# A rotation with one product and one backwards addition, a three-stage sigmoid and a re-ordered timetable, in a two-batch sparse-attention block on one Trainium2 core

## The chip, the cores and the metric

The program runs on one core of one Trainium2 chip. The metric is the device time of one execution in microseconds (us). The kernel before was timed in three runs: 612.03, 618.89 and 615.24 us, median 615.24 us. A fourth execution was profiled; all rows below come from it.

The engines of a core each work through their own list of instructions in order: PE (TensorE, matrix products and transposes), DVE (VectorE), ACT (ScalarE), POOL (GpSimd) and SP (SyncE, here only a queue that issues transfers). They meet through semaphores.

## The reference

Two sequences of 1024 tokens, 128 features, pass through a half-weighted feed-forward part, an attention with selected keys, and a second half-weighted feed-forward part:

```
def _pope(x, angles):
    cos, sin = (jnp.cos(angles), jnp.sin(angles))
    mu1, mu2 = jnp.split(jax.nn.softplus(x), 2, axis=-1)
    return jnp.concatenate([mu1 * cos - mu2 * sin, mu1 * sin + mu2 * cos], axis=-1)
...
    s_i = jax.nn.relu(jnp.einsum('bthd,bsd->bths', q_i, k_i))
    I = jnp.einsum('bths,h->bts', s_i, idx_w)
    I = jnp.where(local[None], jnp.inf, I)
    I = jnp.where(causal[None], -jnp.inf, I)
    _, idx = jax.lax.top_k(I, kk)                          # kk = 96
...
    kr_sel = (x @ W_kr)[bi, idx]
    key_r = _pope(kr_sel, angles_k[None, None, :, :])      # angle by rank in the list
...
    h = jax.nn.silu(gate) * up                             # feed-forward part
...
x = x + 0.5 * ffn(layernorm(x)); x = x + attn(layernorm(x)); x = x + 0.5 * ffn(layernorm(x))
```

64 of the 96 selected keys are the local window; the other 32 are picked by the index scores. There are 8 heads with 64 content features (held as 32 latent ones) and 32 rotated features.

## The kernel before

**Tiles.** The 2 x 1024 tokens are 16 tiles of 128 (tiles 0 to 7 are the first sequence). A tile goes through: layer norm, gate and up products, sigmoid, down product (parts norm1, gate1, act1, hid1, sum1); a second norm and the projections (statm, normm, proj); key rows (krow), written to a table in HBM by SP; index scores against all earlier keys of its sequence (index0 to index3); four rounds of "eight largest" on DVE (pick0 to pick3), the last of which leaves a transposed list of positions, `idxT`; query rotation (rope0, rope1); then four quarters of attention (key, score, turn, value); and the second feed-forward part (mix, norm2, gate2, act2, hid2, sum2).

**Gathers.** For most quarters POOL fetches the picked rows from the table, 8 indirect transfers a quarter, 376 in all, one instruction each (L621). For tile n it first waits for the table's rows of that tile, then for its list, then for the attention of tile n-4 (its buffer). The quarters of the early tiles (0, 1, 2 and 8 to 11), 13 in all, called hot, don't use POOL: SP sends the list to HBM and spreads it over all partitions (`spread_picks`, L589 to L604), DVE compares it with the key numbers (L1104), and PE multiplies the result with split key rows.

**SP's queue.** SP issues in a fixed order. `spread_picks` of a tile waits at L597 until DVE has made the comparisons of the hot tile before it, since they read the same buffer. The table rows of tile 11 stand directly behind the spread of tile 10.

**The order.** `TIMETABLE` gives each part of each tile a place on each engine; `run_parts` sorts them. Between places nothing is dynamic. `WARM` says how many unneeded 128x128 transposes PE does at each `warm` place (L1412).

**The lines of the change.** A softplus is max(x, 0) + ln(1 + exp(-|x|)); ACT makes Abs, Exp and Ln, DVE adds max(x, 0). For a rotation of (a, b) DVE first lays out four halves a, b, b, a, multiplies them by cos, cos, -sin, sin and adds the first pair to the second. For a tile's key row the three pieces of (a, b, b, a) are written at L941, the product is L948 and the sum L952; for queries L1031, L1046 and L1048; for gathered keys the three products read the gathered row directly, L1067 to L1069, and the sum is L1072. The sigmoid of a gate is exp(min(x, 0) - ln(1 + exp(-|x|))): ACT's `gate` makes Abs (L687), Exp (L689), Ln (L691), DVE's `log_sigmoid` the difference (L910), ACT's `sigmoid` the last Exp (L697), and DVE's `hidden` the products (L917, L919).

## Time and profile before

| | |
|---|---|
| median of three runs | 615.24 us (612.03 to 618.89) |
| the profiled execution | 618.48 us |
| its span, first to last instruction | 616.6 us |
| mean granted PE clock | 0.935 of full speed |
| busy: PE, DVE, ACT, POOL | 532.6, 491.1, 432.2, 370.3 us |

Busy times are sums over an engine's instructions. The time of the execution is 1.9 us longer than its span, for what lies around the instructions. A matrix product's end is modelled, so PE's figure is not PE at its peak, and part of it are the unneeded transposes. An average over the span hides that the stages have different limits; the rows below therefore come with the stretch in which they lie. In a row of a timeline, the number in brackets at the end is how long the engine sat idle before the instruction, and what ended that.

### The profile page before, as it was taken

What the parts mean: (1) busy time and instruction counts of PE and PEld (TensorE: products, weight loads), DVE (VectorE), ACT (ScalarE), POOL (GpSimd) and SP (SyncE); (2) the same over time, 40 slices, a digit from 0 to 9 for tenths busy, and PEclk for the clock granted to TensorE, in tenths of its full rate; (3) what the DMA queues carried; (4) which work ended last, traced back from release to release, by engine and by line L of the source; (5) the groups of instructions that cost most, each with busy time, mean ns of one, the idle gap of its engine ahead of it and who ended that gap; (6) DMA issues with size and microseconds to landing.
All of it is one profiled execution on the core that took longest, in us unless ns stands there. A gap on an engine that the chain in (4) does not pass through costs nothing.

```text
span 616.6 us, 19950 instructions
## 1 busy us (share of the span) xinstructions
PE 532.6 (86%) x7585; PEld 408.2 (66%) x7585; DVE 491.1 (80%) x1639; ACT 432.2 (70%) x1370; POOL 370.3 (60%) x380
## 2 busy tenths in 40 slices
PE   6988997988978889788989899999796799689896
PEld 5677766675856667666776677686663676567675
DVE  2489999997969849996789999999985979955542
ACT  5376896768494774797887877868685578579771
POOL 0000677777777777777775712777777767777400
PEclk9599996999899989797899899999997799889999
DMA  5212313111111111134142102311111111111100
GB/s 148 59 38 72 92 28 97 30 29 27 30 29 31 27 33 26 32 65 101 29 116 78 28 10 78 105 29 27 33 28 33 26 25 35 28 33 33 24 8 9
DMA packets 32878, 27.92 MB, mean 45 GB/s; under 512 B 16656, under 2 KB 22416, under 8 KB 32784
## 3 DMA queue, kind: packets, MB, share of 16 engines
q0 software_dynamic: 12032, 12.34, 8.8%
q1 hardware_dynamic: 20064, 14.04, 8.3%
q8 instruction: 61, 1.00, 0.7%
q10 hardware_dynamic: 688, 0.27, 0.2%
q14 instruction: 33, 0.27, 0.1%
HBM read 24.93 MB, written 1.69 MB: 43 GB/s over the span
## 4 chain that ended last, share of the span: by engine, by line
DVE 28%; POOL 24%; PE 20%; issue 14%; ACT 10%; DMA 2%; SPq 1%; DVEq 0%; ACTq 0%; POOLq 0%
POOL gath L621 24%; DVE idx L1003 4%; DVE top L1001 4%; DVE isc L1008 3%; PE ps_f L1227 3%; DVE isc L967 3%; PE ps_f L1233 2%; PE ps_f L1402 2%; PE ps_i L1261 2%; DVE sm L1119 2%; DMA gath<-key_table,idxT 1%; DVE q_rot L1046 1%; ACT pr L811 1%; PE ps_ss L1387 1%; ACT qT L774 1%
## 5 line engine op out<-in xcount | busy, mean ns | idle before, releaser
L621 POOL DMA_INDIRECT gath<-key_table,idxT x376 | 370.1, 984 | 208.2 <-issue 119.4
L1261 PE MATMUL ps_i<-kiT,qiT 128*128 128x512 f32 (+5 forms) x192 | 72.4, 495 | 11.3 <-DVE rows L941 7.4
L811 ACT ACTIVATE pr<-sm,nmx 128x208 f32<-128x208 f32 x128 | 58.8, 464 | 10.6 <-DVE nmx L1119 9.9
L820 ACT ACTIVATE pr<-pr,rden 128x208 f32<-128x208 f32 x128 | 52.6, 463 | 15.4 <-DVE rden L1129 15.3
L774 ACT COPY qT<-ps_i 64x256 f32<-64x256 f32 x128 | 46.7, 365 | 15.4 <-PE ps_i L1286 14.1
L1261 PEld LDWEIGHTS ps_i<-kiT,qiT 128*128 128x128 f32 x192 | 31.0, 196 | 36.2 <-DVE rows L941 14.5
L1412 PE MATMUL ps_tp<-cst 128*128 128x128 f32 x354 | 52.3, 291 | 2.7 <-DMA cst<-in_shape_constants 2.7
L733 ACT ACTIVATE pos_s<-ps_i 128x512 f32<-128x512 f32 (+5 forms) x96 | 41.9, 453 | 16.1 <-PE ps_i L1261 14.8
L1119 DVE CUSTOM_DVE_ANT_0 sm<-ps_ss,cst 128x208 f32<-128x208 f32 x128 | 42.6, 368 | 9.8 <-PE ps_ss L1352 8.8
L792 ACT COPY kT<-ps_tk 128x512 f32<-128x512 f32 x64 | 37.3, 583 | 17.9 <-PE ps_ss L1352 15.0
L1412 PE MATMUL ps_f<-cst 128*128 128x128 f32 x361 | 49.1, 279 | 0.0
L967 DVE SCALAR_TENSOR_TENSOR isc<-pos_s,iw_b,isc 128x512 f32<-128x512 f32 (+5 forms) x72 | 41.4, 575 | 6.5 <-ACT pos_s L733 2.9
L1412 PEld LDWEIGHTS ps_tp<-cst 128*128 128x128 f32 x354 | 42.2, 149 | 6.0 <-DMA cst<-in_shape_constants 2.7
L1314 PE MATMUL ps_tk<-cst,gath 128*128 128x128 f32 x256 | 42.2, 290 | 3.1 <-ACT kT L792 1.6
L1001 DVE MAX8 top<-isc 128x8 f32<-128x96 f32 (+7 forms) x64 | 44.2, 690 | 0.1
L1003 DVE FIND_INDEX8 idx<-top,isc 128x8 uint32<-128x96 f32 (+7 forms) x64 | 44.1, 689 | 0.0
L1412 PEld LDWEIGHTS ps_f<-cst 128*128 128x128 f32 x361 | 40.4, 142 | 2.7 <-issue 2.2
L1347 PE MATMUL ps_ss<-keysT,qT 64*128 64x80 f32 x256 | 30.3, 312 | 12.1 <-DVE oT L1137 11.3
L1387 PEld LDWEIGHTS ps_ss<-prTw,c_win 80*32 80x32 f32 x1024 | 19.2, 111 | 32.0 <-issue 17.3
L1347 PEld LDWEIGHTS ps_ss<-keysT,qT 64*128 64x128 f32 x256 | 21.1, 194 | 27.5 <-issue 23.1
L1233 PE MATMUL ps_f<-wdT,hid 128*128 128x128 f32 x192 | 33.0, 316 | 7.0 <-DVE hid L919 6.8
L1387 PE MATMUL ps_ss<-prTw,c_win 80*32 80x32 f32 x1024 | 25.9, 203 | 15.1 <-DVE nmx L1119 12.0
(161 smaller groups left out, 1298.7 us busy)
## 6 DMA issues: line engine op xcount, KB each, us to landing
early<-picks_scratch SPq DMA_DIRECT2D x8, 1024.0 KB, 6.3
gath<-key_table,idxT POOLq DMA_INDIRECT x376, 2.4
gath<-key_table SPq DMA_DIRECT2D x8, 128.0 KB
out<-xs SPq DMA_DIRECT2D x64, 16.0 KB
cst<-in_shape_constants SPq DMA_DIRECT2D x1, 596.0 KB, 4.3
xs<-in_L_attn_x SPq DMA_DIRECT2D x4, 128.0 KB, 3.1
key_table<-rows SPq DMA_DIRECT2D x16, 32.0 KB, 1.5
xs<-in_L_attn_x SPq DMA_DIRECT2D x4, 80.0 KB, 2.3
```

The costliest lines, as they stand in the source:

```text
L621: pool.indirect_dma_start(gath[:, n % RING, slot(g), :], None, table[0:(n + 1) * P, :], bass.IndirectOffsetOnAxis(ap=idxT[:, n % RING, g:g ...
L774: last = nc.scalar.copy(qT[par * KD:(par + 1) * KD, r, v, :, :, e, :], src[:, par])
L811: last = nc.scalar.activation(pr[:, k % 2, q, :], sm[:, k % 2, q, :], ACT.Exp, bias=nmx[:, k % 2, q:q + 1], scale=-1.0, accum_out=den[:, k ...
L820: last = nc.scalar.activation(pr[:, k % 2, q, :], pr[:, k % 2, q, :], ACT.Copy, scale=rden[:, k % 2, q:q + 1])
L967: ins = nc.vector.scalar_tensor_tensor(dst, pos_s[:, h, a:a + w], iw_b[:, h:h + 1], dst, ALU.mult, ALU.add)
L1001: nc.vector.max(top8[:, e], isc[:, 0:w]).then_inc(R["top"], 1)
L1003: last = nc.vector.max_index(idx[:, n % 2, e], top8[:, e], isc[:, 0:w]).then_inc(R["topi"], 1)
L1119: last = nc.vector.tensor_tensor_reduce(sm[:, k % 2, q, :], ps_s[q][:, 0:SW], m, -SCALE, 3.0e38, ALU.add, ALU.min, nmx[:, k % 2, q:q + 1])
L1261: nc.tensor.matmul(ps_i[1 - e][:, 0:w], qiT[:, h, :], kiT[:, b, a:a + w], start=True, stop=True).then_inc(R["iscore"], 1)
L1347: nc.tensor.matmul(ps_s[q][:, SC:SW], qT[half, r, 1, d].rearrange("k g e f -> k (g e f)"), keysT[half, r, a:a + WIN], start=True, stop=True)
L1387: last = nc.tensor.matmul(ps_s[q][g * DC:(g + 1) * DC, OUT:OUT + GROUP * NH], keys, weights, start=(part == 0), stop=(part == 1), skip_gro ...
L1412: nc.tensor.transpose(unread, ident, ident)
```

## The change

It does five things.

1. **Rotation.** The four halves become two: (a, b) is multiplied once by a table of (cos, cos) and (sin, -sin), the operand being read twice through a stride of zero, and the second product is added with its halves read in backward order (`[::-1]`). The laid-out copies (b, a) go: two of three instructions at L941 and at L1031, and two of three at L1067 to L1069. The semaphore `rows_all` goes with them; its waiters wait for `rows_mu`.
2. **Sigmoid.** x is clamped at -80 by DVE, reading PSUM; then ACT makes Exp(-x), Ln(1 + .) and Exp(-.), one after the other. The Abs on ACT, the difference on DVE and the separate ACT part `act1`/`act2` go. DVE's part `act1`/`act2` is now the clamp, ahead of ACT's work instead of in its middle.
3. **Timetable.** All engines' places are rewritten, POOL's order and the number of gathers stay.
4. **WARM.** 93 entries with 700 transposes instead of 99 with 721.
5. Buffers shrink to the new shapes. The position lists remain 32-bit.

```
-                nc.scalar.activation(f_abs[:, :], ps_f1[:, 0:HID], ACT.Abs).then_inc(R["ab" + k], 1)
-                nc.scalar.activation(f_abs[:, :], f_abs[:, :], ACT.Exp, scale=-1.0).then_inc(R["ex" + k], 1)
+                act.wait_ge(R["cl" + k], n + 1)
+                nc.scalar.activation(f_cl[:, :], f_cl[:, :], ACT.Exp, scale=-1.0).then_inc(R["ex" + k], 1)
                 act.wait_ge(R["ex" + k], n + 1)
-                nc.scalar.activation(f_ln[:, :], f_abs[:, :], ACT.Ln, bias=1.0).then_inc(R["ln" + k], 1)
-            def sigmoid(k):
-                    act.wait_ge(R["lsig" + k], n + 1)
-                    nc.scalar.activation(f_sig[:, :], f_sig[:, :], ACT.Exp).then_inc(R["sig" + k], 1)
+                nc.scalar.activation(f_ln[:, :], f_cl[:, :], ACT.Ln, bias=1.0).then_inc(R["ln" + k], 1)
+                act.wait_ge(R["ln" + k], n + 1)
+                nc.scalar.activation(f_sig[:, :], f_ln[:, :], ACT.Exp, scale=-1.0).then_inc(R["sig" + k], 1)
...
-                    dve.wait_ge(R["ln" + k], n + 1)
-                    nc.vector.scalar_tensor_tensor(f_sig[:, :], ps_f1[:, 0:HID], 0.0, f_ln[:, :],
-                                                   ALU.min, ALU.subtract).then_inc(R["lsig" + k], 1)
+                    dve.wait_ge(R["gu" + k], n + 1)
+                    nc.vector.tensor_scalar(f_cl[:, :], ps_f1[:, 0:HID], LOWEST, None, ALU.max).then_inc(R["cl" + k], 1)
...
-                for dst, a in ((0, 0), (DR, HALF), (DR + HALF, 0)):
-                    w = DR if dst == 0 else HALF
-                    nc.vector.scalar_tensor_tensor(q_mu[:, :, dst:dst + w], q[:, :, DC + a:DC + a + w], 0.0,
-                                                   q_ln[:, :, a:a + w], ALU.max, ALU.add).then_inc(R["q_mud"], 1)
+                nc.vector.scalar_tensor_tensor(q_mu[:, :, :], q[:, :, DC:KD], 0.0, q_ln[:, :, :], ALU.max, ALU.add).then_inc(R["q_mud"], 1)
...
+                tr = trig[:, RANKS, :, :].rearrange("p (o a e) f -> p o a (e f)", o=1, a=2).to_broadcast([P, 2 * GROUP, 2, DR])
+                mu = gath[:, r, gs, DC:KD].rearrange("p g (o d) -> p g o d", o=1).to_broadcast([P, 2 * GROUP, 2, DR])
-                nc.vector.tensor_tensor(g_rot[:, :, 0:DR], mu, tr[:, :, 0:DR], ALU.mult)
-                nc.vector.tensor_tensor(g_rot[:, :, DR:DR + HALF], mu[:, :, HALF:DR], tr[:, :, DR:DR + HALF], ALU.mult)
-                nc.vector.tensor_tensor(g_rot[:, :, DR + HALF:2 * DR], mu[:, :, 0:HALF], tr[:, :, DR + HALF:2 * DR],
-                                        ALU.mult).then_inc(R["g_rm"], 1)
+                nc.vector.tensor_tensor(g_rot[:, :, :, :], mu, tr, ALU.mult).then_inc(R["g_rm"], 1)
-                nc.vector.tensor_tensor(gath[:, r, gs, DC:KD], g_rot[:, :, 0:DR], g_rot[:, :, DR:2 * DR],
+                c, s = [g_rot[:, :, k, :].rearrange("p g (e f) -> p g e f", e=2) for k in range(2)]
+                nc.vector.tensor_tensor(gath[:, r, gs, DC:KD].rearrange("p g (e f) -> p g e f", e=2), c, s[:, :, ::-1, :],
                                         ALU.add).then_inc(R["g_done"], 1)
...
-        "hot": [(59, 60, 85, 101, 113, 306, 307, 380, 382, 406, 422, 425, 462)],
+        "hot": [(58, 60, 81, 87, 108, 311, 322, 379, 384, 409, 426, 429, 462)],
```

Three places show what the new timetable does. The first is DVE before the comparison of tile 9's last hot quarter (`hot`, the one that opens SP's spread of tile 10). Before (q_mu and q_rot are the query rotation of tile 11, statsm the norm of tile 12):

```order
L1031 SCALAR_TENSOR_TENSOR q_mu<-ps_i,q_ln 128x8x32
L1031 SCALAR_TENSOR_TENSOR q_mu<-ps_i,q_ln 128x8x16 x2
L1046 TENSOR_TENSOR q_rot<-q_mu,trig 128x512
L1048 TENSOR_TENSOR qrow<-q_rot 128x8x32
L926 SCALAR_TENSOR_TENSOR xs<-ps_f,xs 128x128
L1046 TENSOR_TENSOR q_rot<-q_mu,trig 128x512
L1048 TENSOR_TENSOR qrow<-q_rot 128x8x32
L889 BN_STATS statsm<-xs 128x6
L891 BN_AGGR mvm<-statsm 128x2
L1104 TENSOR_SCALAR hot<-early,cst 128x1024 x2
L899 TENSOR_SCALAR xnm<-xs,mvm,rstdm 128x128
L1129 RECIPROCAL rden<-den 128x2 x2
```

And after:

```order
L1015 SCALAR_TENSOR_TENSOR q_mu<-ps_i,q_ln 128x256
L1030 TENSOR_TENSOR q_rot<-q_mu,trig 128x512
L1033 TENSOR_TENSOR qrow<-q_rot 128x8x32
L1112 RECIPROCAL rden<-den 128x2
L1030 TENSOR_TENSOR q_rot<-q_mu,trig 128x512
L1033 TENSOR_TENSOR qrow<-q_rot 128x8x32
L1120 COPY oT<-ps_ss 128x2x8x4
L1087 TENSOR_SCALAR hot<-early,cst 128x1024 x2
L891 TENSOR_SCALAR xnm<-xs,mvm,rstdm 128x128
```

Two reciprocals and one copy of an attention result (oT) of tile 8 now stand ahead of the comparison instead of behind it.

The second is DVE before the first comparison of tile 8, which needs the spread of tile 8's list. Before:

```order
L899 TENSOR_SCALAR xn<-xs,mv,rstd 128x128
L1148 SCALAR_TENSOR_TENSOR xs<-ps_f,xs 128x128
L889 BN_STATS stats<-xs 128x6
L891 BN_AGGR mv<-stats 128x2
L1129 RECIPROCAL rden<-den 128x2
L1137 COPY oT<-ps_ss 128x2x8x4
L1119 ISA sm,nmx<-ps_ss,cst 128x208
L1119 ISA nmx 128x1
L1119 ISA sm,nmx<-ps_ss,cst 128x208
L1119 ISA nmx 128x1
L1104 TENSOR_SCALAR hot<-early,cst 128x1024 x2
L941 SCALAR_TENSOR_TENSOR rows<-ps_i,k_ln 128x32
```

And after:

```order
L1052 TENSOR_TENSOR g_rot<-gath,trig 128x512
L1055 TENSOR_TENSOR gath<-g_rot 128x8x32
L908 TENSOR_TENSOR f_gu<-ps_f,f_sig 128x384
L910 TENSOR_TENSOR hid<-ps_f,f_gu 128x384
L917 SCALAR_TENSOR_TENSOR xs<-ps_f,xs 128x128
L881 BN_STATS statsm<-xs 128x6
L883 BN_AGGR mvm<-statsm 128x2
L1112 RECIPROCAL rden<-den 128x2
L1087 TENSOR_SCALAR hot<-early,cst 128x1024
L930 SCALAR_TENSOR_TENSOR rows<-ps_i,k_ln 128x32
```

The second comparison of tile 8 (it was the x2) now follows later, behind key rows and split rows, and a gate's products (f_gu, hid) stand ahead of the first.

The third is ACT at its end, the gates of tiles 14 and 15. Before:

```order
L687 ACTIVATE f_abs<-ps_f 128x384
L689 ACTIVATE f_abs<-f_abs 128x384
L691 ACTIVATE f_ln<-f_abs 128x384
L820 ACTIVATE pr<-pr,rden 128x208 x2
L697 ACTIVATE f_sig<-f_sig 128x384
```

And after:

```order
L685 ACTIVATE f_cl<-f_cl 128x384
L687 ACTIVATE f_ln<-f_cl 128x384
L689 ACTIVATE f_sig<-f_ln 128x384
L812 ACTIVATE pr<-pr,rden 128x208 x2
```

A gate is one visit to ACT instead of two.

## Rows read from the trace of the kernel before

**Rows 1.** Busy time in one stretch (PE, PEld, DVE, ACT, POOL; clock, DMA share, GB/s).
```profile
218.00:375.00 157.00, 139.16 (x2017) 108.24 (x2015) 133.53 (x468) 118.26 (x384) 102.90 (x105) 0.91 0.20 51
```

**Rows 2.** POOL's timeline: its first gather, the three behind a gap, its last.
```profile
64.20 1.10 POOL L621 DMA_INDIRECT gath<-key_table,idxT  x1 [63.76 <-DVE idxT L1019]
...
337.28 0.94 POOL L621 DMA_INDIRECT gath<-key_table,idxT  x1 [5.36 <-issue]
381.47 0.94 POOL L621 DMA_INDIRECT gath<-key_table,idxT  x1 [23.81 <-DMA key_table<-rows]
498.18 0.94 POOL L621 DMA_INDIRECT gath<-key_table,idxT  x1 [1.91 <-issue]
577.86 0.94 POOL L621 DMA_INDIRECT gath<-key_table,idxT  x1 [0.30 <-issue]
```

**Rows 3.** DVE's timeline: lists of tiles 11, 14 and 15 leave.
```profile
368.69 0.18 DVE L1023 TENSOR_SCALAR idxT<-idxT 128x32 uint32<-128x32 uint32 x1
497.26 0.18 DVE L1023 TENSOR_SCALAR idxT<-idxT 128x32 uint32<-128x32 uint32 x1
533.22 0.18 DVE L1023 TENSOR_SCALAR idxT<-idxT 128x32 uint32<-128x32 uint32 x1
```

**Rows 4.** DVE's timeline: key rows of tile 11, tile 9's last comparison.
```profile
351.67 0.33 DVE L941 SCALAR_TENSOR_TENSOR rows<-ps_i,k_ln 128x32 f32<-128x32 f32 x3
373.00 1.40 DVE L1104 TENSOR_SCALAR hot<-early,cst 128x1024 bf16<-128x1024 uint32 x2
```

**Rows 5.** SP's timeline: tile 10's spread, tile 11's key rows behind it.
```profile
374.48 0.37 SPq L604 DMA_DIRECT2D early<-picks_scratch  x1
374.96 1.28 SPq L568 DMA_DIRECT2D key_table<-rows  x1
```

**Rows 6.** DVE's timeline: a gathered key, first product and sum; later, a wait for gathers.
```profile
46.76 0.42 DVE L1067 TENSOR_TENSOR g_rot<-gath,trig 128x256 f32<-128x256 f32 x1
...
47.61 0.42 DVE L1072 TENSOR_TENSOR gath<-g_rot 128x256 f32<-128x256 f32 x1
...
220.38 0.42 DVE L1067 TENSOR_TENSOR g_rot<-gath,trig 128x256 f32<-128x256 f32 x1 [2.49 <-DMA gath<-key_table,idxT]
```

**Rows 7.** DVE's timeline: key rows, then a query rotation.
```profile
34.67 0.35 DVE L941 SCALAR_TENSOR_TENSOR rows<-ps_i,k_ln 128x32 f32<-128x32 f32 x3
...
40.95 0.81 DVE L1031 SCALAR_TENSOR_TENSOR q_mu<-ps_i,q_ln 128x256 f32<-128x256 f32 x3
41.79 0.69 DVE L1046 TENSOR_TENSOR q_rot<-q_mu,trig 128x512 f32<-128x512 f32 x1
```

**Rows 8.** DVE by line and shape, whole span: busy us, mean ns, idle before.
```profile
L1031 DVE SCALAR_TENSOR_TENSOR q_mu<-ps_i,q_ln 128x256 f32<-128x256 f32 x16 | 6.6, 410 | 0.0
L941 DVE SCALAR_TENSOR_TENSOR rows<-ps_i,k_ln 128x32 f32<-128x32 f32 x16 | 3.0, 189 | 6.0 <-ACT k_ln L723 5.8
L910 DVE SCALAR_TENSOR_TENSOR f_sig<-ps_f,f_ln 128x384 f32<-128x384 f32 x32 | 17.6, 549 | 15.3 <-ACT f_ln L691 15.3
L851 DVE TENSOR_SCALAR early<-wg_i 128x384 f32<-128x384 int32 x1 | 0.4, 352 | 0.0
```

**Rows 9.** DVE by line in 218 to 375 us (same columns).
```profile
L1072 DVE TENSOR_TENSOR gath<-g_rot 128x256 f32<-128x256 f32 x16 | 6.9, 428 | 0.6
L910 DVE SCALAR_TENSOR_TENSOR f_sig<-ps_f,f_ln 128x384 f32<-128x384 f32 x9 | 4.9, 548 | 2.8 <-ACT f_ln L691 2.8
L1031 DVE SCALAR_TENSOR_TENSOR q_mu<-ps_i,q_ln 128x128 f32<-128x128 f32 (+1 forms) x15 | 4.0, 322 | 0.0
L941 DVE SCALAR_TENSOR_TENSOR rows<-ps_i,k_ln 128x16 f32<-128x16 f32 (+1 forms) x15 | 1.7, 171 | 2.8 <-ACT k_ln L723 2.8
```

**Rows 10.** The chain that ended last, at the last gate (start, us).
```profile
608.13 0.50 ACT f_abs L687
...
610.35 0.53 ACT f_sig L697
...
610.91 0.57 DVE f_gu L917
```

More of the change, by code:

```diff
@@ L481, in macaron_block @@
         k_ln = sb("k_ln", [P, DR])
[L482 to L483 removed]
+        rows = sb("rows", [P, RING, KD])
+        k_rot = sb("k_rot", [P, 2, DR])
         krow = sb("krow", [P, 2, KD])
@@ L831, in turn @@
                                ps_tp[0:WIN, 2 * SC:512]).then_inc(R["prT_done"], 1)
-            run_parts("ACT", {"stat1": lambda n: stat("1", n), "norm1": turned("1"), "gate1": gate("1"), "act1": sigmoid("1"),
+            run_parts("ACT", {"stat1": lambda n: stat("1", n), "norm1": turned("1"), "gate1": gate("1"),
                        "statm": lambda n: stat("m", n), "normm": turned("m"), "proj": proj,
```

179 lines of the change are left out of this document (85 added, 94 removed), and 125 rows, old and new, of the table TIMETABLE.

## The prediction

> **What bounds the kernel now.** I read the busy shares first, then POOL's timeline, then what opens each of its gaps, and last the chain that ended last. PE is busiest on average, but that decides nothing. POOL issues 376 gathers, the first at 64.2 us and the last ending at 578.8 us [rows 2]. Three times it sits idle for longer than the usual 0.30 us: 5.36, 23.81 and 1.91 us, 30.2 us beyond that 0.30. The other 514.6 - 30.2 = 484.4 us are 1.29 us a gather, back to back. So the span is 64.2 (until the first list) + 484.4 (gathers) + 30.2 (gaps) + 37.8 (tail, 578.8 to 616.6). The change leaves the gathers alone. It can gain only in the other three terms, 132 us together, and a DVE instruction is worth something only where DVE opens one of them.
>
> The large gap is tile 11's. Its list was ready at 368.9 us [rows 3] and its key rows at 352.0 us [rows 4]. But SP issued those rows only at 374.96 us, behind the spread of tile 10, which went out at 374.48 us [rows 5], as soon as DVE had ended tile 9's last comparison at 374.4 us [rows 4]. They landed near 381 us. So DVE's progress to that comparison sets the gap. Between 218 and 375 us DVE is busy 133.5 of 157 us, PE 139.2 [rows 1]. Before 218 us it is the other way round: at 220.4 us DVE had been waiting 2.49 us for a gather [rows 6], so DVE time saved between 64 and 218 us is returned as waiting.
>
> **The change, part by part.** DVE instructions overlap a little, so I cost them from start to start, not by their means.
>
> *Gathered key, 64 times.* Three products take from 46.76 to 47.61 us, 0.85 us [rows 6]. One product of 512 elements, with an operand repeated by a zero stride as here, takes 0.69 us [rows 7], with 0.03 us to the next 0.72. Saved 0.13 us. (The three means would promise 0.29 us; the overlap has already taken half.) The sum stays at 0.42 us if reading backwards is free. No row shows a backward read. The two ends are free, and one more cycle an element: 256 elements more cost 0.69 - 0.42 = 0.27 us [rows 6, 7]. I take free, since the same elements are read, only from another start, and keep 0.27 us for the range. The Trainium skill (SBUF — State Buffer, the note on cachelines in its part on ports) has the penalty begin where fewer than two elements of a 16-byte line are used; the runs here are 16 elements, so by it the sum is unchanged too; no row shows it.
>
> *Query rotation, 16 times.* Three instructions 0.81 us [rows 7] become one of 0.41 us [rows 8]: saved 0.40 us. *Key rows, 16 times.* 0.35 us [rows 7] become 0.19 us [rows 8]: saved 0.16 us. PE's second index product and SP's table rows wait for the one instead of three; that is the same 0.16 us.
>
> *Clamp for difference, 32 times.* DVE's 0.55 us [rows 8] become a one-source operation on the same 384 elements in PSUM. Its ends are 0.35 us (a one-source operation on 384 elements in SBUF) and 0.55 us (the difference, from PSUM) [rows 8]. I take 0.55 us, the row with the same source, so DVE saves nothing. The Trainium skill (VectorE: DVE Perf Modes, "Why PSUM operands drop a tier") says that fp32 from PSUM runs at one element a cycle, which is the 0.55 us; by the other end DVE would save 0.2 us a gate more, 1.8 us over the nine gates of 218 to 375 us.
>
> *Sigmoid on ACT, 32 times.* One pass of 0.50 us goes, and one handing over. Exposed, a gate runs from 608.13 to 610.91 us, 2.78 us, until DVE's product starts [rows 10]; now 0.57 + 3 x 0.53 + 4 x 0.02 = 2.24 us. Saved 0.54 us where exposed. ACT's 16 us of busy time otherwise lie beside DVE and POOL.
>
> *PE:* 21 fewer unneeded transposes; I cost them at nothing. PE waits for others in every stretch; if it didn't, they would gain a little.
>
> *Order.* Two reciprocals and one copy now stand ahead of tile 9's last comparison, some 0.5 us. Ahead of tile 8's first comparison there is no longer much slack, but I find about the same DVE work between the list and it as before.
>
> **The sum on the path.**
> - To the first list: tiles 0 and 1 have two query rotations, two quarters of known keys, two key rows: 0.80 + 0.26 + 0.32 = 1.4 us, and one exposed gate, 0.5 us: 1.9 us. POOL carries it unchanged to 218 us.
> - 218 to 375 us: 16 keys, 15 / 3 = 5 query rotations and 5 key rows [rows 9]: 2.1 + 2.0 + 0.8 = 4.9 us. DVE also waited 2.8 us for Ln of a gate and 2.8 us for Ln of key rows [rows 9]; the first gets earlier work in front, and I take half of it, 1.4 us. Less 0.5 us for the order: 5.8 us. Tile 11's gathers then start at 381.5 - 1.9 - 5.8 = 373.8 us.
> - Tile 14's gap of 1.91 us closes: at the rate of the stretch before (4.9 us in 157) DVE saves 3.8 us more by 497 us, so its list comes at 497.4 - 11.5 = 485.9 us, when POOL is free only at 496.3 - 7.7 = 488.6 us. 1.6 us.
> - Tail: the last gate fully, another in part, a key: 1.0 us.
>
> In all 1.9 + 5.8 + 1.6 + 1.0 = 10.3 us. The span becomes 606.3 us and the profiled execution's 618.48 us 608.2 us. That execution lies 3.2 us above the median of the runs shown, so against 615.24 us I predict **604.9 us**, 1.7% less. By the upper end for the backward read, the keys lose 0.14 us instead of winning 0.13, query rotations (two sums) lose 0.14, and the stretch 218 to 375 us changes from -5.8 to +1 us: about 613 us.
>
> What is late next: the first gap (tile 10's) may close, but that gives nothing by itself, as tile 11 starts when its rows come. After tile 14 it is tile 15's list, out at 533.4 us [rows 3]; its 32 gathers end with the last at 578.8 us, so they begin 32 x 1.25 us earlier (0.94 + 0.31 for an undisturbed one [rows 2]), at 538.8 us. This slack of 5.4 us stays, since DVE's list moves by 11.5 us and more, and POOL by 9.3 us.
>
> **The rivals.**
> 1. *More than the arithmetic.* In 218 to 375 us DVE idles 157 - 133.5 = 23.5 us [rows 1]. If the new order takes half of that out, tile 11's gap nearly closes: 10 us more, about 595 us. For it: two thirds of the idle are small waits for PE and ACT, which a better order can cover. Against: the order is nearly the old one, with moves of a few places, and SP's queue keeps the rows of tile 11 behind the spread.
> 2. *PE is the bound.* It is busy 139.2 of 157 us in the stretch [rows 1]. If DVE only waits longer for PE, the 5.8 us are lost, and with them the 1.6 us of tile 14: 612.3 us. Against: part of PE's busy time are unneeded transposes, which are there because PE has time.
> 3. *The wait moves in front of DVE's products (slower).* DVE used to wait for Ln, 15.3 us in all [rows 8], with one ACT pass still to come, then 0.53 us before the products. Now three passes lie between its clamp and its products. Where DVE comes to the products early, it waits up to two passes more, 1.06 us, and everything behind it on DVE waits too, the comparisons and lists included. Over 4 + 9 gates to 375 us and 6 more to tile 14's list that is 20 us against the 10.3 us saved: about 615 us + 10 = 625 us. It decides from 0.55 us a gate on. Against: nearly everywhere the new order puts a round of picks or a key between clamp and products, 1 us and more, often 2 to 3.
> 4. *The backward read costs.* 613 us, as above; on its own it doesn't make the kernel slower than before.
>
> **How the numbers follow.** Within 1% of 615.24 us (609.1 to 621.4 us) a measurement of this kernel can't tell a change from none. Forecast 0.50, own range 599 to 610 us (half of the mid-stretch term either way, the clamp's lower end, 3 us for the runs' own spread). More than the arithmetic 0.18, PE the bound 0.16, the backward read 0.07, the moved wait 0.09. The range reaches from 593 us (rival 1) to 614 us (rivals 2 and 4) and leaves out the moved wait and a part of rival 1. Faster by over 1%: nearly all of the forecast (0.48), rival 1 (0.18), 0.03 of the rest, 0.69. Slower by over 1%: 0.07. The same: 0.24.
>
> **What would show it.** The keys' product at 0.69 us and their sum at 0.42 us; the clamp at 0.55 us (0.35 if I am wrong). POOL's first gather near 62 us, 376 gathers at 1.29 us each, a gap before tile 11 of about 16 us (tile 10's closed or below 5 us), none before tile 14. SP still issuing tile 11's rows directly behind tile 10's spread, near 367 us. The prediction is wrong if the gap before tile 11 stays above 22 us or is below 10 us, if DVE waits in front of its products for more than 5 us in all, or if another list comes later than POOL does.

## The result, and the profile of the changed kernel

The changed kernel takes **610.69 us** (median of 18 runs, 608.44 to 615.05) against 615.84 us of the kernel before beside it (18 runs); the ratio is 0.9938, 95% interval 0.991 to 0.9966. Twice more, on other occasions, it took 608.90 us (ratio 0.988, 0.9826 to 0.9933) and 610.48 us (0.9931, 0.9892 to 0.997). So it gains some 4 to 7 us, not the 10.3 us forecast. The profiled execution took 610.22 us, its span 608.4 us.

The stretch before tile 11, same columns as [rows 1]:

```profile
218.00:374.00 156.00, 137.25 (x2151) 107.77 (x2150) 132.23 (x428) 117.86 (x388) 102.79 (x105) 0.96 0.23 58
```

POOL's timeline, the gathers that answer to [rows 2]:

```profile
63.88 1.24 POOL L619 DMA_INDIRECT gath<-key_table,idxT  x1 [63.43 <-DVE idxT L1005]
...
333.03 0.95 POOL L619 DMA_INDIRECT gath<-key_table,idxT  x1 [0.74 <-issue]
374.21 0.94 POOL L619 DMA_INDIRECT gath<-key_table,idxT  x1 [21.30 <-DMA key_table<-rows]
490.08 0.94 POOL L619 DMA_INDIRECT gath<-key_table,idxT  x1 [1.00 <-issue]
572.34 0.94 POOL L619 DMA_INDIRECT gath<-key_table,idxT  x1 [0.30 <-issue]
```

SP's timeline, as [rows 5]:

```profile
367.27 0.37 SPq L602 DMA_DIRECT2D early<-picks_scratch  x1
367.74 0.45 SPq L566 DMA_DIRECT2D key_table<-rows  x1
```

Tile 10's gap is nearly closed, tile 11's is 21.3 us, and its key rows still leave directly behind tile 10's spread. That spread waits for tile 9's last comparison, which ends at 367.20 us (before at 374.40 us). From 218 us to that end, the kernel before first, then the changed one (same columns as [rows 1]):

```profile
218.00:374.40 156.40, 138.56 (x2002) 107.65 (x2000) 132.95 (x465) 118.03 (x383) 102.90 (x105) 0.91 0.20 51
218.00:367.20 149.20, 131.12 (x2012) 102.77 (x2010) 125.79 (x405) 111.51 (x365) 102.79 (x105) 0.95 0.22 53
```

DVE is busy 7.2 us less and the stretch is 7.2 us shorter, so DVE's idle time in it is unchanged (23.4 us in both). But the last gather ends only 5.5 us earlier than before (573.3 for 578.8 us), although tile 11 starts 7.3 us earlier: something is given back between tile 11 and the end.

DVE by line and shape over the whole span (busy us, mean ns, idle before), as [rows 8]:

```profile
L1052 DVE TENSOR_TENSOR g_rot<-gath,trig 128x512 f32<-128x512 f32 x64 | 44.0, 687 | 13.6 <-DMA gath<-key_table,idxT 13.1
L1055 DVE TENSOR_TENSOR gath<-g_rot 128x256 f32<-128x256 f32 x64 | 27.3, 426 | 2.2
L908 DVE TENSOR_TENSOR f_gu<-ps_f,f_sig 128x384 f32<-128x384 f32 x32 | 17.7, 553 | 7.9 <-ACT f_sig L689 7.8
L902 DVE TENSOR_SCALAR f_cl<-ps_f 128x384 f32<-128x384 f32 x32 | 17.7, 552 | 14.5 <-PE ps_f L1210 14.3
```

The row of the kernel before that answers to the third, from the same view:

```profile
L917 DVE TENSOR_TENSOR f_gu<-ps_f,f_sig 128x384 f32<-128x384 f32 x32 | 17.6, 549 | 1.9 <-ACT f_sig L697 1.6
```

The arithmetic is what was forecast: product 0.69, sum 0.43 (426 ns, 427 before over the whole span), clamp 0.55 us. DVE's busy time falls from 491.1 to 475.2 us. The wait in front of f_gu grew from 1.9 to 7.9 us.

An exposed gate in the tail, from ACT's and DVE's timelines, answers to [rows 10]:

```profile
601.08 0.52 ACT L685 ACTIVATE f_cl<-f_cl 128x384 f32<-128x384 f32 x1 [2.29 <-DVE f_cl L902]
601.63 0.53 ACT L687 ACTIVATE f_ln<-f_cl 128x384 f32<-128x384 f32 x1
602.19 0.53 ACT L689 ACTIVATE f_sig<-f_ln 128x384 f32<-128x384 f32 x1
```

```profile
600.49 0.56 DVE L902 TENSOR_SCALAR f_cl<-ps_f 128x384 f32<-128x384 f32 x1 [2.38 <-PE ps_f L1210]
602.75 0.56 DVE L908 TENSOR_TENSOR f_gu<-ps_f,f_sig 128x384 f32<-128x384 f32 x1 [1.70 <-ACT f_sig L689]
```

From 600.49 to 602.75 us it is 2.26 us; forecast were 2.24, before 2.78.

One thing has to be known before starts are compared. The profiled executions of one and the same kernel begin in two ways, told apart by PE's granted clock in 16 to 28 us (the third number from the end). The kernel before, its first profile and its second:

```profile
16.00:28.00 12.00, 11.57 (x93) 6.49 (x94) 7.25 (x23) 4.92 (x17) 0.00 (x0) 0.56 0.26 72
16.00:28.00 12.00, 11.81 (x97) 7.05 (x98) 6.34 (x19) 3.82 (x12) 0.00 (x0) 1.00 0.28 72
```

With 0.56 its first gather starts at 64.2 us, with 1.00 at 66.5 us. All profiles of this case fall on one side or the other, 0.52 to 0.60 or 1.00, and wherever a kernel was profiled on both sides, the first gather comes later with 1.00. Why a higher granted clock goes with a later start is open. The table below marks the sides as l (lower) and h (higher).

### The profile page after: what moved, and what is told of

Its sections match the earlier page's. It is cut to its first block, busy times and chain, and to the rows that moved or that the text cites. A ratio compares the mean times of both kernels' runs of the same rounds, so it can differ in the third digit from the quotient of the medians.

```text
span 608.4 us, 19684 instructions
## 1 busy us (share of the span) xinstructions
PE 531.3 (87%) x7564; PEld 405.9 (67%) x7564; DVE 475.2 (78%) x1447; ACT 419.5 (69%) x1338; POOL 373.2 (61%) x380
## 4 chain that ended last, share of the span: by engine, by line
POOL 33%; PE 27%; DVE 16%; issue 14%; ACT 7%; DMA 2%; SPq 0%; DVEq 0%; POOLq 0%; ACTq 0%
POOL gath L619 33%; PE ps_f L1210 4%; PE ps_i L1244 3%; DVE idx L989 2%; PE ps_f L1385 2%; DVE top L987 2%; PE ps_f L1216 2%; DVE isc L994 2%; DMA gath<-key_table,idxT 2%; PE ps_tk L1314 2%; DVE isc L953 2%; PE ps_ss L1330 2%; PE ps_ss L1335 1%; PE ps_ss L1370 1%; PE ps_tk L1297 1%
## 5 line engine op out<-in xcount | busy, mean ns | idle before, releaser
L1395 PE MATMUL ps_f<-cst 128*128 128x128 f32 x441 | 59.8, 281 | 0.0
L1052 DVE TENSOR_TENSOR g_rot<-gath,trig 128x512 f32<-128x512 f32 x64 | 44.0, 687 | 13.6 <-DMA gath<-key_table,idxT 13.1
L1395 PEld LDWEIGHTS ps_f<-cst 128*128 128x128 f32 x441 | 50.0, 143 | 3.1 <-issue 2.6
L1395 PE MATMUL ps_tp<-cst 128*128 128x128 f32 x254 | 38.9, 294 | 2.7 <-DMA cst<-in_shape_constants 2.7
L1216 PEld LDWEIGHTS ps_f<-wdT,hid 128*128 128x128 f32 x192 | 27.9, 216 | 18.6 <-DVE hid L910 16.9
L1330 PE MATMUL ps_ss<-keysT,qT 64*128 64x80 f32 x256 | 30.8, 316 | 10.3 <-DVE oT L1120 8.8
L1347 PE MATMUL ps_tp<-cst,pr 128*128 128x128 f32 x128 | 34.7, 297 | 3.5 <-ACT pr L812 3.0
```

The lines of the kernel that those rows point to most:

```text
L1216: last = nc.tensor.matmul(ps_f2[:, HID:512], hid[:, c, :], wdT[:, c, :], start=(c == 0), stop=(c == HC - 1))
L1330: nc.tensor.matmul(ps_s[q][:, SC:SW], qT[half, r, 1, d].rearrange("k g e f -> k (g e f)"), keysT[half, r, a:a + WIN], start=True, stop=True)
L1395: nc.tensor.transpose(unread, ident, ident)
```

## The experiments

All times beside each other were taken with the kernel before on the same chip, whose median was 615.38, 616.91, 616.61, 615.85 and 615.67 us in the five sets (experiments 1 to 4, 5 to 8, 9 to 12, 13 to 16, 17 and 18). "First", "tile 11" and "end" are the start of the first gather, the start of tile 11's and the end of the last, in us, from POOL's timeline (l and h at "first" as said above); "long" counts the gathers (of 376) of more than 1.2 us.

| kernel | median | ratio to before | first | tile 11 | end | mean gather | long |
|---|---|---|---|---|---|---|---|
| before (two profiles) | | 1 | 64.2 l, 66.5 h | 381.5, 382.9 | 578.8, 579.4 | 0.983, 0.982 | 20, 19 |
| changed (three) | 610.69, 608.90, 610.48 | 0.9938, 0.988, 0.9931 | 63.9 h, 63.9 h, 63.2 l | 374.2, 374.8, 374.8 | 573.3, 573.4, 573.9 | 0.991, 0.986, 0.994 | 34, 29, 36 |
| rot_old (two) | 612.61, 613.59 | 0.9968, 0.9957 | 63.7 l, 65.9 h | 377.9, 380.0 | 574.6, 576.5 | 0.996, 0.993 | 29, 28 |
| rot_old_keys2 | 612.85 | 0.9956 | 64.3 l | 376.3 | 572.8 | 0.983 | 13 |
| both_old | 618.87 | 1.0073 | 65.8 h | 383.7 | 580.8 | 0.992 | 31 |
| early | 610.49 | 0.991 | 65.9 l | 377.2 | 575.4 | 0.988 | 30 |
| start2 | 610.02 | 0.990 | 61.6 l | 373.1 | 572.1 | 0.992 | 35 |
| order_oldrot (two) | 607.12, 607.99 | 0.9835, 0.9888 | 64.2 l, 63.0 l | 376.0, 373.2 | 572.5, 570.4 | 0.985, 0.987 | 23, 22 |
| after_sp | 605.92 | 0.9823 | 63.8 h | 363.8 | 569.2 | 0.997 | 38 |
| keys3 (two) | 605.97, 605.03 | 0.9869, 0.9839 | 64.0 h, 62.7 l | 374.3, 372.8 | 569.1, 567.4 | 0.983, 0.981 | 15, 19 |
| keys3_best | 600.40 | 0.9772 | 63.9 h | 361.4 | 564.7 | 0.985 | 19 |
| keys2_best | 598.97 | 0.9742 | 62.6 l | 360.1 | 562.4 | 0.981 | 16 |

An undisturbed gather takes 0.944 us. The next table sums what the gathers took beyond that, up to tile 10, where tile 11's gap can absorb it, and from tile 11 on, where no large gap follows:

| kernel | beyond 0.944 us, up to tile 10 | the same from tile 11 on | long ones from tile 11 on |
|---|---|---|---|
| before (two profiles) | 8.6, 8.0 us | 6.1, 6.3 us | 7, 8 |
| changed (three) | 8.9, 7.9, 10.0 | 8.6, 8.2, 8.7 | 17, 16, 17 |
| keys3 (two) | 9.7, 9.2 | 5.0, 4.9 | 3, 6 |
| rot_old (two) | 12.5, 11.8 | 7.0, 6.8 | 9, 9 |
| rot_old_keys2 | 8.2 | 6.4 | 6 |

**1. Rotation alone, on the old order.** The old timetable, WARM and sigmoid, with the new rotation:

```
- TIMETABLE, WARM of the change          + TIMETABLE, WARM of before
- clamped(k); gate(k) with three passes  + log_sigmoid(k); gate(k), sigmoid(k) of before
```

> Only the rotation is changed; sigmoid, order of the parts and WARM are those of the kernel before. Theory A (DVE's arithmetic opens tile 11's gap and the first list, as in the prediction): first gather 1.2 to 1.4 us earlier, tile 11's gathers 5 to 6 us earlier, time 0.9% below the kernel before (ratio 0.989 to 0.993). Theory B (the saved instructions are returned as waits, and what the changed kernel won comes from the new order): ratio 0.997 to 1.001, tile 11's gathers less than 2 us earlier.

Measured: 612.61 us, ratio 0.9968 (0.9938 to 0.9997). The rotation alone is worth 2.8 us, between the two theories: tile 11 starts 3.6 us earlier, where theory A wanted 5 to 6 and theory B less than 2. Its gathers are longer (0.996 us, 29 long ones, before 20).

**2. Rotation and sigmoid, on the old order.** DVE's clamp stands where its difference stood, ACT's three passes where the sigmoid's last pass stood:

```
- TIMETABLE, WARM of the change    + those of before; "gate1": old row of "act1", "gate2": old row of "act2"
```

> Rotation and sigmoid changed, every part left at its old place (the clamp where the difference stood, ACT's three passes together where its last Exp stood), old WARM. Theory A, that the three passes behind the clamp cost where DVE comes to the products early: slower than the rotation alone by 0.5 to 2% (ratio to before 0.995 to 1.01), DVE waiting over 10 us in front of f_gu. Theory B, that the sigmoid is free or a gain at any order: within 0.2% of the rotation alone, waits in front of f_gu below 5 us.

Measured: 618.87 us, ratio 1.0073 (1.0041 to 1.0105), 6.3 us above rot_old. The wait in front of f_gu, rot_old's row first, then both_old's (same columns as above):

```profile
L916 DVE TENSOR_TENSOR f_gu<-ps_f,f_sig 128x384 f32<-128x384 f32 x32 | 17.6, 550 | 2.2 <-ACT f_sig L696 2.0
```

```profile
L908 DVE TENSOR_TENSOR f_gu<-ps_f,f_sig 128x384 f32<-128x384 f32 x32 | 17.8, 555 | 14.7 <-ACT f_sig L689 14.4
```

This is rival 3, the moved wait, at the old places: 12.5 us more of waiting, 6.3 us of time, as theory A had it. In the new order the wait is 7.9 us.

**3. The changed kernel again.** No edit.

> The changed kernel once more, for its ratio on this chip and a second trace. If the 3 us more that its 376 gathers took in its first trace belong to the change, they are there again (mean gather above 0.990 us, against 0.984 before). If they are chance, the mean differs from 0.992 by as much as the kernels do. Ratio expected 0.992 to 0.996.

Measured: 608.90 us, ratio 0.988, a little below the 0.992 to 0.996 expected, though its interval reaches to 0.9933. No gather starts more than 1.1 us away from its place in the first profile. The mean gather is 0.9865 us: still longer than before's 0.983, but below the 0.990 that the expectation had asked for.

**4. The first clamp earlier (early).** DVE: act1 of tile 0 ahead of the trigonometric tables; ACT: gate1 of tile 0 ahead of latent, gate1 of tile 1 ahead of normm of tile 0; PE: hid1 of tile 0 ahead of norm1 of tile 1:

```
-  ACT "latent": [(4,)],  "gate1": [(6, 14, ...)],  "normm": [(13, ...)]
+  ACT "latent": [(5,)],  "gate1": [(4, 13, ...)],  "normm": [(14, ...)]
```

> The changed kernel with tile 0's clamp moved on DVE ahead of the sine tables (where DVE waits for the constants until 16.6 us), ACT's three passes of tile 0 ahead of the copies of the latent weights, and tile 0's down product, sum and norm in the old order. Theory A (the new order of the start puts three ACT passes behind DVE's wait for the constants and so loses 1.5 to 2 us of the first list): first gather 1.5 to 2.2 us before that of the changed kernel (63.88 us), that is about 62 us, and the time 0.2 to 0.35% below it. Theory B (the start is bound by the transfer of the constants or by PE): first gather within 0.4 us of 63.88.

Measured: 610.49 us, ratio 0.991 (0.9873 to 0.9947); the first gather came at 65.9 us, not at 62. On the same side of the start (l) the changed kernel's came at 63.2 us. The three passes of tile 1's gate now stood in front of the copy of xnTm on which tile 0's projections wait. A missed expectation that led to experiment 7.

**5. The old rotation in the new order (order_oldrot).** The change's timetable, WARM and sigmoid, before's rotation:

```
- one product of 512, one sum read backwards     + three products, one sum (keys, queries)
- one instruction for q_mu and one for rows      + three and three
```

> The changed kernel (new order, sigmoid in three stages) with the rotation of before: three products for gathered keys and queries, three instructions for key rows and query logs. Theory: the shorter rotation is worth in the new order what it was worth alone in the old one, 2.8 us, so about 612 to 613 us here, tile 11's gathers 2 to 3 us later than 374.2 us. Rival A, the prediction's sum: the rotation was 1.4 us of the first list, 4.9 us up to tile 11 and 1 us of tile 14, so 616 us or more. Rival B: the new order has slack for the rotation, and its time is that of the changed kernel within 1 us.

Measured: 607.12 us (0.9835, 0.98 to 0.9869). The changed kernel wasn't run beside it, but 607.12 us lies 1.8 us and more below each of its three medians, which all three theories excluded. Either the new rotation is worth nothing in the new order or it costs.

**6. SP's order (after_sp).** Tile 11's key rows ahead of tile 10's spread:

```
-  SP "krow": [(0, 2, 4, 6, 7, 8, 9, 12, 14, 17, 20, 22, 24, ...)], "spread": [(1, 3, 5, 16, 18, 21, 23)]
+  SP "krow": [(0, 2, 4, 6, 7, 8, 9, 12, 14, 17, 20, 21, 24, ...)], "spread": [(1, 3, 5, 16, 18, 22, 23)]
```

> The changed kernel with SP issuing tile 11's key rows ahead of tile 10's spread of picks. Theory (SP's queue keeps tile 11 waiting, DVE the rest): tile 11's gathers start at its list, about 362 us instead of 374 us, its gap falls from 21 to 8 us, but tile 14's list comes from DVE at 489 us as before, so its gap grows to about 10 us and the whole gains at most 2 us. Rival: POOL alone bounds the rest, the lists of tiles 12 to 15 have slack or come earlier too, and the kernel gains 8 to 12 us. Second rival: the rows are not ready earlier and nothing moves.

Measured: 605.92 us (0.9823, 0.9785 to 0.9861). SP's timeline:

```profile
345.32 0.35 SPq L566 DMA_DIRECT2D key_table<-rows  x1
...
368.56 0.37 SPq L602 DMA_DIRECT2D early<-picks_scratch  x1
```

The rows leave 22 us earlier, tile 11 starts at 363.8 us. Its list, not its rows, now opens it, and tile 12's list the next gap, as POOL shows:

```profile
402.81 0.94 POOL L619 DMA_INDIRECT gath<-key_table,idxT  x1 [7.15 <-issue]
```

So 10.4 us of earlier start became 3 to 5 us of time by the medians (4 to 5 us by the spans). The theory's bound of 2 us was too low: it put the next gap at tile 14, but tile 14's list came 4 us earlier too. The rival's 8 to 12 us were too high.

**7. A better start (start2).** As experiment 4, but ACT's passes for tile 1 stay behind normm of tile 0 (gate1 `(4, 14, ...)`, normm `(13, ...)`).

> The changed kernel with DVE's first clamp ahead of the trigonometric tables and ACT's three passes for it ahead of the latent weights; the second tile's passes stay where the change has them. Theory (the first clamp is late because DVE stands at the tables until 16.6 us): first gather near 62 us instead of 63.9 us, and up to 1.5 us less in all, since DVE returns the rest as waiting before 218 us. Rival: the first list is set by a later wait for the second tile's gate, the first gather stays at 63.9 us, and the time is that of the changed kernel within 1 us.

Measured: 610.02 us (0.990, 0.986 to 0.9941). The first gather comes at 61.6 us, 2.3 us before that of the changed kernel's first profile, but the two lie on different sides of the start. On its own side (l) the changed kernel has 63.2 us, and 62.6 and 62.1 us in the traces of experiments 8 and 13, which are this kernel up to the last tile. That leaves 0.5 to 1.6 us, and by the medians no gain is resolved.

**8. Gathers beside one kind of DVE instruction (gathers_alone).** Behind the last tile, 16 gathers in each of six phases:

```
+ PHASES = (("none", 0), ("psum_one", 30), ("psum_two", 30), ("one", 60), ("half", 60), ("two", 36))
+ nc.vector.tensor_scalar(o, m_a[:, :], 1.5, None, ALU.mult)          # "one": SBUF, 512 elements
+ nc.vector.tensor_tensor(o, m_a[:, :], m_b[:, :], ALU.mult)          # "two": two SBUF operands
+ nc.vector.tensor_tensor(o, ps_f2[:, 0:512], m_b[:, :], ALU.mult)    # "psum_two": PSUM and SBUF
```

> The changed kernel, and behind its last tile six phases of 16 gathers each on POOL, while DVE does nothing, or repeats one instruction of 512 elements: a one-source product from PSUM, a product of PSUM and SBUF, a one-source product from SBUF, a one-source comparison from SBUF into bf16, a product of two SBUF operands. Theory (a gather is lengthened only while DVE reads in a mode that uses both of its SBUF ports): 0.94 us a gather in the first three phases, 1.0 to 1.2 us in the others. Rival A: only two SBUF operands lengthen it. Rival B: the long gathers have to do with DMA traffic, and all six phases are alike. The phases add some 130 us to the time, which says nothing.

Measured: POOL's timeline, one gather each with DVE idle, beside the PSUM products (30 one-source, then 30 with an SBUF operand), and beside the one-source SBUF product and the comparison:

```profile
605.55 0.94 POOL L635 DMA_INDIRECT gath<-key_table,idxT  x1 [0.30 <-issue]
...
634.73 0.94 POOL L635 DMA_INDIRECT gath<-key_table,idxT  x1 [0.30 <-issue]
...
647.58 0.94 POOL L635 DMA_INDIRECT gath<-key_table,idxT  x1 [1.93 <-DVE m_c L1165]
...
677.53 1.09 POOL L635 DMA_INDIRECT gath<-key_table,idxT  x1 [0.30 <-issue]
...
701.28 1.09 POOL L635 DMA_INDIRECT gath<-key_table,idxT  x1 [0.30 <-issue]
```

DVE's timeline of the first PSUM phase:

```profile
625.75 14.44 DVE L1178 TENSOR_SCALAR m_c<-ps_f 128x512 f32<-128x512 f32 x24
```

An instruction with a source in PSUM leaves the gather at 0.94 us, also where its second source is in SBUF; one with a single source in SBUF makes it 1.09 us, every one of them once it runs. Its step 1.09 + 0.30 = 1.39 us is four DVE intervals of 0.35 us (60 in 21.0 us). The two-operand product held up the first gather (1.27 us) and no other: its interval of 0.62 us fits twice into 1.25 us. The SBUF phases lock, so a phase's mean says less than hoped. The two PSUM phases don't: their interval is 0.60 us (30 in 18.0 us), the gathers' step of 1.25 us is no whole number of it, and so the ends of 14 gathers met DVE's instruction at every place without one being longer. So the theory holds for one SBUF source against PSUM. For two SBUF sources back to back the expected 1.0 to 1.2 us did not come, the first gather apart.

**9. The changed kernel beside the next three (after_third).** No edit.

> The changed kernel again, beside the next three on the same chip: 608 to 611 us, ratio to before 0.988 to 0.994, gathers of 0.99 us on average.

Measured: 610.48 us, 0.994 us a gather, as expected.

**10. order_oldrot again.** No further edit.

> The new order and sigmoid with the old rotation again, now beside the changed kernel. If the old rotation is really no loss in the new order: 606 to 609 us and at or below the changed kernel's. Rival: the first run's lead was the spread of the medians, and on one chip it is 1 to 3 us above the changed kernel.

Measured: 607.99 us, ratio 0.9888 (0.9832 to 0.9945), 2.5 us below the changed kernel beside it; the intervals of the two overlap. With experiment 5 it says: the new rotation as a whole gains nothing in the new order.

**11. Only the gathered keys' product cut (keys3).**

```
-  mu = gath[:, r, gs, DC:KD].rearrange("p g (o d) -> p g o d", o=1).to_broadcast([P, 2 * GROUP, 2, DR])
-  nc.vector.tensor_tensor(g_rot[:, :, :, :], mu, tr, ALU.mult).then_inc(R["g_rm"], 1)
+  mu = gath[:, r, gs, DC:KD]
+  nc.vector.tensor_tensor(g_rot[:, :, 0, :], mu, tr[:, :, 0, :], ALU.mult)
+  nc.vector.tensor_tensor(g_rot[:, :, 1, 0:HALF], mu[:, :, 0:HALF], tr[:, :, 1, 0:HALF], ALU.mult)
+  nc.vector.tensor_tensor(g_rot[:, :, 1, HALF:DR], mu[:, :, HALF:DR], tr[:, :, 1, HALF:DR], ALU.mult).then_inc(R["g_rm"], 1)
```

> The changed kernel with only the gathered keys' product cut into three (256, 128 and 128 elements, as before the change); the sum still reads backwards, queries and key rows are as in the change. Theory (the one product of 0.69 us holds up the gathers that it meets for longer than three short ones): the 376 gathers cost about 2 us less in all (mean 0.985 instead of 0.991 us), which pays for the 0.13 us more a key on DVE; 606 to 609 us, no more than the changed kernel. Rival (it is query and key rows, or chance in how the instructions fall): gathers stay at 0.991 us and the time is 1 to 3 us above the changed kernel.

Measured: 605.97 us (0.9869), 4.5 us below the changed kernel beside it (their intervals, 0.9816 to 0.9921 and 0.9892 to 0.997, overlap a little; experiment 15 repeats it), although a key takes 0.86 us to its sum again, not 0.72. DVE by line in 374 to 490 us, the changed kernel first, then keys3:

```profile
L1052 DVE TENSOR_TENSOR g_rot<-gath,trig 128x512 f32<-128x512 f32 x13 | 8.9, 685 | 6.4 <-DMA gath<-key_table,idxT 6.3
```

```profile
L1052 DVE TENSOR_TENSOR g_rot<-gath,trig 128x256 f32<-128x256 f32 x15 | 6.3, 419 | 2.2 <-DMA gath<-key_table,idxT 2.2
```

With the single product DVE waits 6.3 us for gathers, with three 2.2 us: it is ready sooner, and the gathers are late. The second table says by how much: from tile 11 on the gathers take 8.2 to 8.7 us beyond 0.944 us each in the changed kernel and 5.0 and 4.9 us with three products. With the 0.7 us by which tile 14's gap shrinks, that is the 4 us by which this stretch is shorter (198.9 and 194.7 us from tile 11 to the last gather's end). One place, POOL's and DVE's timelines of the changed kernel:

```profile
415.15 0.94 POOL L619 DMA_INDIRECT gath<-key_table,idxT  x1 [0.31 <-issue]
416.40 1.36 POOL L619 DMA_INDIRECT gath<-key_table,idxT  x1 [0.30 <-issue]
```

```profile
416.26 0.68 DVE L1052 TENSOR_TENSOR g_rot<-gath,trig 128x512 f32<-128x512 f32 x1
416.97 0.43 DVE L1055 TENSOR_TENSOR gath<-g_rot 128x256 f32<-128x256 f32 x1
417.32 0.69 DVE L950 TENSOR_SCALAR isc<-pos_s,iw_b 128x512 f32<-128x512 f32 x1
```

The gather runs the length of product and sum, and ends at 417.76 us, inside the next product, which itself takes 0.69 us; the same product in keys3 (at 418.73 us) took 0.48. In this one place it looks as if both engines lose.

**12. keys3 with experiments 6 and 7 (keys3_best).** The three edits together.

> The same with two more edits: SP issues tile 11's key rows ahead of tile 10's picks, and DVE's first clamp and ACT's passes for it come earlier. If the gains add: 2 us (tile 11, 4 us at most) + 1 us (start) below keys3, 602 to 605 us. Rival: one bound behind them, tile 14's or 15's list, takes them back, and it is within 1 us of the kernel in which only SP's order is changed, 605.9 us.

Measured: 600.40 us (0.9772, 0.9719 to 0.9826), 5.6 us below keys3 and below the 602 to 605 us expected. The gain is that of SP's order: tile 11 starts at 361.4 us instead of 374.3. The start adds nothing that can be seen: on the same side (h) the first gather comes at 63.9 us, against 64.0 in keys3.

**13. Key patterns by themselves (gathers_alone2).** As experiment 8:

```
+ PHASES = (("old_key", 18), ("new_key", 20), ("two448", 40), ("two512", 36), ("two256", 66), ("two128", 100))
```

> As gathers_alone, with six other phases of 16 gathers, while DVE repeats: the old key pattern (products of 256, 128, 128 and after them one of 256 elements, each of two SBUF operands), the new one (512, then 256), and single products of 448, 512, 256 and 128 elements. Theory (a gather that meets such a product waits for its end): the mean gather is longer in the new pattern than in the old one by 0.05 us or more, and among the single products the worst gathers are the longer the longer the product, up to 1.27 us for 512 elements. Rival: the two patterns give the same mean within 0.02 us, and the loss of the changed kernel has another cause.

Measured, one gather of each of the six phases in their order:

```profile
612.22 1.02 POOL L635 DMA_INDIRECT gath<-key_table,idxT  x1 [0.30 <-issue]
...
637.48 0.94 POOL L635 DMA_INDIRECT gath<-key_table,idxT  x1 [0.31 <-issue]
...
663.30 1.30 POOL L635 DMA_INDIRECT gath<-key_table,idxT  x1 [0.30 <-issue]
...
690.80 0.94 POOL L635 DMA_INDIRECT gath<-key_table,idxT  x1 [0.30 <-issue]
...
713.45 1.04 POOL L635 DMA_INDIRECT gath<-key_table,idxT  x1 [0.31 <-issue]
...
736.26 17.27 POOL L635 DMA_INDIRECT gath<-key_table,idxT  x1 [0.30 <-issue]
753.83 0.94 POOL L635 DMA_INDIRECT gath<-key_table,idxT  x1 [0.30 <-issue]
```

The expectation failed: the old pattern gave 1.02 us a gather, the new one 0.94, and the single products don't follow their length. Phases of one repeated pattern lock: a gather's step is a whole number of DVE intervals (448 elements: 1.30 + 0.30 = 1.60 us, three of 0.54), and some lock where it isn't touched. What a product does between other work can't be read from it. In the last phase one gather stayed open for 17.27 us and ended 0.8 us behind DVE's last product:

```profile
749.77 2.93 DVE L1179 TENSOR_TENSOR m_c<-m_a,m_b 128x128 f32<-128x128 f32 x14
```

**14. The kernel before again (before_again).** No edit.

> The kernel before, profiled once more. If the first profiled execution was typical: span 616 to 617 us, gathers of 0.984 us on average, tile 11's gap 23.5 us and tile 14's 1.6 us beyond the usual. Rival: it was a long one, and this one's span is 612 to 614 us with a smaller gap of tile 11 or none of tile 14.

Measured: span 617.1 us, execution 618.96 us, tile 11's gap 23.6 us, as expected. But tile 14's gap is 0.75 us here, 0.45 beyond the usual, and not the 1.91 us of the first profile. The profiled executions of before, 618.48 and 618.96 us, both lie about 3 us above its medians, near the upper end of its own runs (the highest of the 18 beside the result was 618.89 us), while the changed kernel's (610.22, 610.3, 610.83 us) lie within 1.4 us of its own. Whether that is more than chance two executions can't tell.

**15. keys3 on another occasion (keys3_again).** No further edit.

> keys3 on another chip: if its lead over the changed kernel is real, 605 to 608 us and a ratio to before of 0.983 to 0.990; if it was the spread of the medians, 0.99 or more.

Measured: 605.03 us, ratio 0.9839 (0.981 to 0.9867). The intervals of the changed kernel's first and third ratios lie wholly above that one; that of its second (0.9826 to 0.9933) overlaps it.

**16. The product in two halves (keys2_best).** As keys3_best, with

```
+  nc.vector.tensor_tensor(g_rot[:, :, 0, :], mu, tr[:, :, 0, :], ALU.mult)
+  nc.vector.tensor_tensor(g_rot[:, :, 1, :], mu, tr[:, :, 1, :], ALU.mult).then_inc(R["g_rm"], 1)
```

> keys3_best with the gathered keys' product cut in two halves of 256 elements instead of three parts. Theory (length of the product): as short as the longest of the three, with one instruction less, so 598 to 601 us, no more than keys3_best's 600.4 us. Rival (the timetable fits the longer key of 0.85 us): about half of the lead is lost, 602 to 604 us.

Measured: **598.97 us**, ratio 0.9742 (0.9707 to 0.9776), the fastest kernel here: 2.6% less than before, 11 us less than the changed kernel. A key takes 0.79 us to its sum, halfway between 0.72 and 0.86, and the lead is kept whole (1.4 us below keys3_best on another occasion, not resolved). So it isn't the longer key that the timetable fits.

**17, 18. The same cut in the old order (rot_old_keys2), beside rot_old again.** The diff of experiment 16 on rot_old.

> The rotation alone in the old order, as rot_old, with the gathered keys' product cut in two halves of 256 elements. Theory (one product of 0.69 us makes more gathers long, whatever the order): gathers beyond 1.2 us fall from 29 to 15 to 22, the mean gather from 0.996 to 0.985 us or less, and the time is 2 to 5 us below rot_old beside it, 607 to 611 us. Rival (the long gathers belong to the new order): no fewer long gathers, and 0 to 2 us above rot_old for one instruction more a key.

> The rotation alone in the old order again, beside rot_old_keys2: 611 to 614 us, 27 to 31 gathers beyond 1.2 us.

Measured: 612.85 and 613.59 us. The long gathers fall from 28 to 13 and the mean from 0.993 to 0.983 us, as the theory said; the time, expected 2 to 5 us lower, doesn't follow (0.7 us, within the intervals). The second table shows why: the shorter gathers lie before tile 11 (8.2 us beyond 0.944 us each, instead of 12.5 and 11.8), where tile 11's gap of 22 us takes the gain back. From tile 11 on only 0.4 to 0.6 us are saved (6.4 for 7.0 and 6.8).

## Why the forecast was wrong

The direction was right, the size was not: 604.9 us forecast, 610.69 measured, 5.8 us too low. By the forecast's own steps, spans first (two profiles of before, three of the change, averaged):

- *Start.* Forecast -1.9 us. Compared on the same side of the start the first gather came 2.6 us earlier (66.5 to 63.9 us, h) or 1.0 to 2.1 us (64.2 to 63.2 us, and to 62.6 and 62.1 us in experiments 8 and 13, l), so the forecast was about right. The pair of profiles, 64.2 and 63.9 us, mixes the two sides. The average is -1.7 us.
- *First gather to tile 11.* Forecast -5.8 us; measured 316.9 to 310.9 us, -5.9. SP's queue behind tile 9's last comparison was read rightly, and tile 11 came at 374 us as forecast. **But the parts of the sum are wrong, and their agreement in total is luck.** The forecast was -4.9 us for the rotation, -1.4 for the gates, +0.5 for the order. In the old order the rotation alone brought -2.7 us in this stretch (rot_old, 314.1 us), the sigmoid +3.8 us (both_old, 317.9 us), and the new order -7.0 us. In the new order the stretch is no longer with the old rotation (order_oldrot, 311.8 and 310.2 us).
- *Tile 11's gap.* Forecast at 16 us, measured 21. Here the sum itself had a slip. If POOL is free 1.9 us earlier and the start comes 7.7 us earlier, 23.8 us become 18.0, and with tile 10's gap closed some 23. The 1.9 us were taken off twice.
- *Tile 11 to the last gather's end.* Forecast -1.6 us; measured 196.9 to 198.9 us, **+2.0**. This is the step of the path that failed: "The change leaves the gathers alone", 376 at 1.29 us. No reason was given for it. From tile 11 on the gathers cost 2.3 us more than before, the long ones rising from 7 and 8 to 16 and 17 (3.0 and 3.1 us beyond 0.944 us each in tiles 12 and 14, before 2.0 and 0.7). The other 1.3 us are tile 14's gap: its list came 8.1 us earlier, not 11.5, so 1.0 us of the gap stayed, and the second profile of before shows that only 0.75 us was there to close. Cutting the one product brings the long gathers to 15 to 19 in the new order and from 28 to 13 in the old, with no other edit; in the new order that is worth 4.5 us, more than the 3.6 us that this step missed.
- *Tail.* Forecast -1.0 us; measured 37.8 to 35.1 us, -2.6. The last gate brought the 0.5 us forecast. The rotation, counted as one key (0.13 us), brought 1.6 us alone (36.1 and 36.2 us in rot_old) and 1.3 us in the new order (36.4 us with the old rotation). How is not shown.
- *From the span to the median.* The spans fell by 8.2 us for 10.3 forecast, the timed medians only by 5.2, 6.5 and 6.1 us. I shifted both kernels by the 3.2 us by which one profile of before lay above its median. In the changed kernel the same shift was -0.5, +1.4 and +0.4 us. In the first pair this is the larger part of the miss: 608.2 us forecast for the profiled execution and 610.22 measured are 2.0 us, the other 3.7 us are this shift.

Of the rivals: the moved wait is real. It is worth 6.3 us at the old places, and the new order holds it at 0.25 us a gate (7.9 / 32), below the 0.55 us from which it was to decide; but my mark of 5 us in all was passed. The backward read costs nothing. More than the arithmetic didn't come as less idling: up to tile 9's last comparison DVE idles 23.4 us in both kernels. That PE bounds the stretch isn't borne out: tile 11 came earlier by what was forecast.

How much each part of the change brings: rotation alone 2.1 to 2.8 us in the old order and nothing in the new one (order_oldrot is no slower with the old one), sigmoid +6.3 us at the old places, the new order 8 to 10 us less on top. The forecast had about 8 us of gain for the rotation, about 3 us for the sigmoid, and 0.5 us of loss for the order. It took each DVE instruction saved on the path at its full length and the order as a small loss; the order turned out to be where the gain lies. What in the order brings it was not tested.

**What is shown and what isn't.** Shown: gathers are lengthened beside back-to-back DVE instructions with one source, in SBUF, and not beside ones with a source in PSUM; a 512-element product of the gathered keys about doubles the long gathers in either order; cutting it is worth 4.5 us in the new order, because there it shortens gathers from tile 11 on, and almost nothing in the old one, where it shortens those in front of tile 11's gap. Argued, not shown: that it is the length of the one product that does it. The Trainium skill (SBUF — State Buffer, "SBUF: two separate sides") says that a DVE instruction in a two-port mode, or with two sources in SBUF against a GpSimd instruction that reads SBUF, takes the port pair shared with GpSimd for its whole length and that the other engine is blocked, and that descriptors written by GpSimd starve beside the two-port modes. The gathers of 1.09 us beside one SBUF source, of 0.94 us beside PSUM and of 1.30 us beside two SBUF sources of 448 elements agree; the 0.94 us beside two of 512 don't show it. The gather of 17.27 us goes beyond it: it stayed open over some 80 short products, not over one. By that rule the change should have been charged for its longer product; the forecast left it out. Open: why one pattern by itself leaves gathers alone (experiment 13), and why the kernel starts in two ways.
